# Who issues the transfers of the transposed probabilities: the sync engine or ACT

## What was changed

The function `weights`, with its two waits and eight transfers, moves from the sync engine's program to ACT's. In ACT's program each call stands directly ahead of the next group's exponential. The sync engine keeps keys, queries, tokens and the layers' weights.

```diff
--- before.py
+++ after.py
@@ -525,19 +525,6 @@
                                 for a in range(2):
                                     sp.dma_start(qb[64 * a:64 * a + 64, pair, :], ab[64 * pair:64 * pair + 64, g % 2, a, :]).then_inc(q_dma.sem, 16)
 
-                        def weights(g):
-
-                            sp.wait_ge(o_ready[1].sem, now.count(o_ready[1], g - 1))
-                            sp.wait_ge(p_tr.sem, now.count(p_tr, g))
-                            for r in range(4):
-                                rows = slice(32 * r, 32 * r + 32)
-                                sp.dma_start(tb[rows, r], ptb[rows, 1]).then_inc(t_dma.sem, 16)
-
-                                if r:
-                                    sp.dma_start(tb[32 * r - 32:32 * r, r], ptb[rows, 0]).then_inc(t_dma.sem, 16)
-                                else:
-                                    sp.dma_start(tb[96:128, 4, 0:12], ptb[rows, 0, 4:16]).then_inc(t_dma.sem, 16)
-
                         col = N if not prev else sp.snap((s + 1) % B * N)
 
                         def next_tokens():
@@ -549,12 +536,8 @@
                         if cur:
                             keys(0)
                             queries(0)
-                        if prev:
-                            weights(-1)
-                        if cur:
                             keys(1)
                             queries(1)
-                            weights(0)
                             keys(2)
                             queries(2)
                             next_tokens()
@@ -564,10 +547,8 @@
                             if new_layer is not None:
                                 sp.wait_ge(wo_ready.sem, now.count(wo_ready, -1))
                                 load_out(new_layer)
-                            weights(1)
                             keys(3)
                             queries(3)
-                            weights(2)
                             if next_layer is not None:
 
                                 load_qkv(layer_rows, range(2, QUADS))
@@ -828,6 +809,19 @@
                             act.wait_ge(s_sub.sem, now.count(s_sub, g))
                             nc.scalar.activation(p[:, :], p[:, :], ACT.Exp).then_inc(p_exp.sem, 1)
 
+                        def weights(g):
+
+                            act.wait_ge(o_ready[1].sem, now.count(o_ready[1], g - 1))
+                            act.wait_ge(p_tr.sem, now.count(p_tr, g))
+                            for r in range(4):
+                                rows = slice(32 * r, 32 * r + 32)
+                                act.dma_start(tb[rows, r], ptb[rows, 1]).then_inc(t_dma.sem, 16)
+
+                                if r:
+                                    act.dma_start(tb[32 * r - 32:32 * r, r], ptb[rows, 0]).then_inc(t_dma.sem, 16)
+                                else:
+                                    act.dma_start(tb[96:128, 4, 0:12], ptb[rows, 0, 4:16]).then_inc(t_dma.sem, 16)
+
                         def evacuate_out(g, pairs=(0, 1)):
                             for pair in pairs:
                                 act.wait_ge(o_ready[pair].sem, now.count(o_ready[pair], g))
@@ -871,7 +865,10 @@
                             inverse_norms(0)
                             evacuate(1, range(4))
                         if prev:
+                            weights(-2)
                             exponentials(-1)
+                            if not cur:
+                                weights(-1)
                         if cur:
                             evacuate_v(0, range(1))
                         if prev:
@@ -882,6 +879,9 @@
                             evacuate(2, (0, 1))
                             evacuate_v(0, range(3, TILES))
                             evacuate(2, (2, 3))
+                        if prev and cur:
+                            weights(-1)
+                        if cur:
                             exponentials(0)
                         if prev:
                             evacuate_out(-1)
@@ -903,6 +903,7 @@
                         if prev:
                             scaled()
                         if cur:
+                            weights(0)
                             exponentials(1)
                             evacuate_v(1, range(3, TILES))
                             evacuate_out(0, (0,))
@@ -912,6 +913,7 @@
                             act.wait_ge(xs_done.sem, now.count(xs_done))
                             nc.scalar.activation(xh[:, :], xs[:, :], ACT.Copy).then_inc(x_hi.sem, 1)
                             inverse_norms(3)
+                            weights(1)
                             exponentials(2)
 
                     act.preload_act_table_set("natural_log_exp_and_others")
```

## The computation

```python
def attn_layer(x, Wqkv, qs, ksc, Wo):
    q, k, v = ...                      # x @ Wqkv, split in heads
    q, k = l2norm(q) * qs, l2norm(k) * ksc
    q, k = ...                         # rotated and scaled by position
    out = local_attention(q, k, v)
    return out.transpose(0, 2, 1, 3).reshape(b, n, INNER) @ Wo
...
    sim = jnp.einsum('bhwie,bhwje->bhwij', bq, bk2) * QK_SCALE
    sim = jnp.where(mask, -jnp.finfo(sim.dtype).max, sim)
    attn = jax.nn.softmax(sim, -1)
    out = jnp.einsum('bhwij,bhwje->bhwie', attn, bv2)
...
for i in range(DEPTH):
    x = attn_layer(shift_tokens(x), ...) + x
    x = ffn_layer(shift_tokens(x), ...) + x
```

## Where the time went without the edit

| | |
|---|---|
| time, median of 3 runs | 3580.86 us (3575.13 to 3580.91) |
| the profiled execution: time | 3578.89 us |
| the profiled execution: span | 3577.1 us |
| matrix engine (PE) busy | 3154.9 us (88%) |
| vector engine (DVE) busy | 3164.0 us (88%) |
| ACT busy | 2295.4 us (64%) |
| GpSimd (POOL) busy | 1896.4 us (53%) |
| issues of the probabilities, by the sync engine | x1344, 64.0 KB each, 2.0 us to landing |

### Its profile

One profiled execution on the slowest core, in us unless ns is written; L12 is line 12 of the kernel. 1 busy time (PEld: TensorE's weight loads), 2 busy tenths in 40 slices (PEclk: granted clock), 3 DMA queues, 4 the chain that ended last, 5 costly groups with the idle time before them and its releaser, 6 DMA issues. The chain is left out here.

```text
span 3577.1 us, 72114 instructions
## 1 busy us (share of the span) xinstructions
PE 3154.9 (88%) x25560; PEld 1980.7 (55%) x25560; DVE 3164.0 (88%) x2723; ACT 2295.4 (64%) x3693; POOL 1896.4 (53%) x823
## 2 busy tenths in 40 slices
PE   6768999999999999999956799999999999999996
PEld 3445655555556555555533555555555555555553
DVE  4458999999999999999924899999999999999995
ACT  1146776776777767767712577777776767777773
POOL 4435655556555655556500656555656565556561
PEclk8679999999999999999978999999999999999998
DMA  5434454454454454454411445445445445445442
GB/s 186 150 110 97 97 142 104 99 140 108 97 141 103 103 136 103 109 133 105 99 40 67 92 102 132 114 99 135 113 101 130 114 100 134 111 101 136 114 98 68
DMA packets 273779, 399.12 MB, mean 112 GB/s; under 512 B 75837, under 2 KB 104249, under 8 KB 273721
## 3 DMA queue, kind: packets, MB, share of 16 engines
q1 hardware_dynamic: 273720, 398.48, 45.4%
HBM read 66.34 MB, written 19.92 MB: 24 GB/s over the span
## 5 line engine op out<-in xcount | busy, mean ns | idle before, releaser
L935 POOL TENSOR_TENSOR f_ab<-f_w,f_rn 128x1024 f32<-128x1024 f32 x192 | 644.7, 3358 | 1013.2 <-DVE f_rn L963 1013.2
L953 DVE TENSOR_TENSOR f_w<-f_ab,f_tan 128x1024 f32<-128x1024 f32 x384 | 730.2, 1940 | 49.3 <-ACT f_ab L810 44.8
L930 POOL TENSOR_TENSOR f_u<-f_u 128x512 f32<-128x512 f32 x384 | 662.1, 1742 | 46.5 <-ACT f_u L809 46.5
L932 POOL TENSOR_TENSOR f_w<-f_w,f_ab 128x1024 f32<-128x1024 f32 x192 | 505.2, 2631 | 285.6 <-DVE f_w L953 285.6
L809 ACT ACTIVATE f_u<-ps 128x512 f32<-128x512 f32 x768 | 459.8, 599 | 215.4 <-PE ps L623 190.4
L679 PE MATMUL ps<-f_tb,f_v 128*64 128x160 f32 (+1 forms) x6144 | 456.4, 303 | 133.6 <-DMA f_tb<-f_pt 97.8
L810 ACT ACTIVATE f_ab<-ps,f_pa 128x512 f32<-128x512 f32 x768 | 533.2, 694 | 0.0
L679 PEld LDWEIGHTS ps<-f_tb,f_v 128*64 128x64 f32 x6144 | 409.7, 141 | 214.8 <-issue 134.7
L621 PE MATMUL ps<-f_xh,f_wh 128*128 128x512 f32 x768 | 403.1, 525 | 29.9 <-DMA f_pa<-pa 17.5
L658 PEld LDWEIGHTS ps<-f_kb,f_qb 128*32 128x32 f32 x12288 | 327.6, 111 | 156.6 <-issue 136.9
L658 PE MATMUL ps<-f_kb,f_qb 128*32 128x128 f32 x12288 | 380.2, 276 | 24.6 <-DMA f_qb<-f_ab 24.6
(11 more groups left out here) (169 smaller groups left out, 5023.5 us busy)
## 6 DMA issues: line engine op xcount, KB each, us to landing
f_kb<-f_ab SPq DMA_DIRECT2D x1536, 64.0 KB, 2.0
f_qb<-f_ab SPq DMA_DIRECT2D x768, 128.0 KB, 2.4
f_tb<-f_pt SPq DMA_DIRECT2D x1344, 64.0 KB, 2.0
f_wh<-split_w SPq DMA_DIRECT2D x48, 384.0 KB, 4.3
f_wl<-split_w SPq DMA_DIRECT2D x48, 384.0 KB, 4.4
a_w_raw<-wqkv SPq DMA_DIRECT2D x24, 384.0 KB, 3.9
split_w<-a_w_hi SPq DMA_DIRECT2D x24, 384.0 KB, 2.3
split_w<-a_w_lo SPq DMA_DIRECT2D x24, 384.0 KB, 2.8
```

The costliest lines, as they stand in the source:

```text
L930: nc.gpsimd.tensor_tensor(u[:, 2 * i + 1, :], u[:, 2 * i, :], u[:, 2 * i + 1, :], ALU.add).then_inc(sq_sum[i].sem, 1)
L932: nc.gpsimd.tensor_tensor(w[:, 0:2, :], w[:, 0:2, :], ab[:, k % 2, 0:2, :], ALU.add).then_inc(q_sum.sem, 1)
L935: nc.gpsimd.tensor_tensor(ab[:, k % 2, 0:2, :], w[:, 0:2, :], rn[:, 0:1, :].broadcast_to([128, 2, N]), ALU.mult).then_inc(rope_q.sem, 1)
L953: nc.vector.tensor_tensor(w[:, a:4:2, :], ab[:, k % 2, 1 - a:4:2, :], tan2[:, a:a + 1, :].broadcast_to([128, 2, N]), ALU.mult).then_inc(tu ...
```

## Measured

Run time went up by 26.8%.

The changed kernel takes 4535.78 us (median of 4 runs, 4533.92 to 4538.11) against 3577.99 us before (4 runs, the three above and one more): 1.2678 times as long, with an interval of 1.2658 to 1.2698. That is 957.8 us more, or 19.95 us for each of the 48 passes. Its profiled execution has a span of 4533.5 us.

The account below looks back on a forecast made before the run. The prediction took the vector engine as leading, the matrix engine following and ACT becoming as full as the pass; a net loss of 4 us in each of 48 passes, 192 us, gave about 3770 us, 8 times in 10 between 3540 and 3970.

Parts of the forecast that it names:

- The vector engine leads, the matrix engine follows: Long stages, five passes: vector engine busy 314.5 of 330 us, matrix engine 301.8, ACT 232.9, leaving ACT 19.4 us a pass.
- The change removes some 3 us of delay: Sync engine's order: transpose done at 1005.19, probabilities' second piece issued at 1008.75 after queries; matrix engine idles 1.8 us a pass.
- An issue costs ACT 0.63 us, 20 us a pass: On ACT, 32 added issues a pass at 0.63 us each, 20 us against 19.4 us free.
- ACT becomes as full as the pass, and 4 us a pass are lost net: Issues fill ACT's free time; not all its dependency waits can vanish, so 4 us net over 48 passes, 192 us.
- The exponential is delayed, and the evacuations and inverse norms behind it with it: On ACT, five microseconds of issue precede the exponential, which has 1.2 us slack; vector engine's 4.41 us turn covers part.
- The other side: Issues hold ACT far less than 0.63 us or land in its waits; freed sync engine returns 1.8 us a pass, about 3495 us; faster 0.24.

## Review

### Why the prediction was wrong

The measured time is 4535.78 us, 957.8 us over before. The main cause is that in ACT's fixed order the transfers of the probabilities start long after their data are ready, some 8 to 9 us in three groups of four; ACT's issue time is the smaller part. With ACT issuing nothing, and only two of the four groups held on the sync engine until ACT's program had reached the places where the changed kernel issues them, the kernel took 4239.58 us, 660.5 us over before; the vector engine's waits for the weighed values and for the projection behind them grew by 627 us. With one group given back to the sync engine the changed kernel fell by 421.9 us to 4113.93 us.

- *The vector engine leads, the matrix engine follows.* It held in so far as the vector engine's waits add up to the loss. Its busy time hardly changed (3164.0 and 3131.3 us), and its new waits are 692 us for the weighed values and for the projection behind them; most of the rest, 203 us, is for inverse norms and exponentials from ACT.
- *The change removes some 3 us of delay, because the sync engine is busy with queries when the transpose is done.* That was one group of four. In the kernel before, it was issued 2.97 us after its transpose, the next three 0.07 us after their transpose (1026.53 to 1026.60, 1041.69 to 1041.76, 1058.61 to 1058.68). After the change the delays in one pass are 8.9, 8.8, 7.9 and 1.6 us (1063.62 to 1072.51, 1084.29 to 1093.09, 1109.52 to 1117.40, 1135.53 to 1137.10). So the change didn't remove a delay but made it six to nine microseconds longer in three groups of four. **This is the step that failed**: the prediction looked at when the old issuer was free, and not at what the new issuer's program has between the moment of the data and the place of the issue. The sum has a term for ACT's issue time and none for this lateness, which cost 660.5 us with two groups held and nothing issued by ACT, and 495 to 604 us when the measured cost of the issues is taken from the 957.8.
- *An issue costs ACT 0.63 us, 20 us a pass.* The size held: a median of 0.61 us each, in a row, with the exponential right behind the last. The Trainium skill says in "Perfetto Trace Analysis", under "DMA Instruction — HWDGE (DVE, Sync)", that the sequencer is free for its next instruction only at the end of the interval that the profile shows; the trace agrees, as the exponential started 0.05 us after the eighth issue had ended.
- *ACT becomes as full as the pass, and 4 us a pass are lost net.* The first half is wrong in kind. In 1100 us of the changed kernel ACT computes for 607.1 us and spends 409 issues of 0.61 us, 250 us, together 78%. ACT isn't full; the rest of its time lies in waits for other engines, and the issues delayed work that others waited for all the same. The second half is mis-sized: with idle transfers of the same shapes issued by ACT, and the real ones left with the sync engine, the kernel took 3932.57 us, 353.5 us or 7.4 us a pass, not 4.
- *The exponential is delayed, and the evacuations and inverse norms behind it with it.* It held for the exponentials and inverse norms: the vector engine waited 58.8 us for the first (2.2 before) and 163.2 for the second (17.3 before). For the evacuations of keys and queries it waited no longer (44.1 us, 44.8 before). They became the price where the same 32 issues were put earlier in ACT's order, ahead of them: that wait was 394.2 us, the values were no longer late (13.2 us of idle time in the whole run) and the kernel still took 4041.79 us.
- *The other side: the freed sync engine gives back 1.8 us a pass.* It didn't come. In the changed kernel the matrix engine's idle time ahead of these multiplications rose from 133.6 to 882.7 us. With the issues early in ACT's order the matrix engine's wait for these transfers did nearly vanish (13.2 us of idle time in all), and the time was still 462.7 us over before.

Part of the lateness is the clock. In one pass the matrix engine had 9.37 us without work, its granted clock in the 4.5 us from its next instruction was 0.50, the 1.2 GHz level, and 32 multiplications with the probabilities took 4.32 us instead of 2.29. That is some 2 of the 9.31 us that the vector engine waited there. The Trainium skill's "TensorE: Matmul & The Clock Gate", "Part 1: The HAM clock gate", describes a clock that falls to half when the engine has been idle, and the row agrees: 0.50 after the idle stretch. How much the whole run pays for the clock was not measured by itself.

### What to carry to other kernels

Before an issue (or any instruction) is moved to another engine, find in the trace when its data are ready and what that engine's program will be doing then: the delay is the distance from that moment to the instruction's place in the new order, and it is paid wherever somebody waits for the result. ACT had 29% of idle time in the five passes that the prediction went by, and wasn't free to take 29% more, since the idle time lay where it waited; count the work that has to stand behind the new instructions instead. Small transfers were dear to issue from an engine that computes: eight of 48 to 64 KB held ACT for 5 us, five times its exponential of 1.06 us.

### What the runs showed of the hardware that was not expected

By the medians two issuers slowed each other little: in the changed kernel an issue of ACT took 0.61 us, and 0.84 us at 1122.01, where the sync engine was issuing too; landing went from 2.0 to 2.1 us. With idle issues on ACT the sync engine's issues of the probabilities took 0.59 us, as before. The Trainium skill says in "DMA: Bandwidth & Descriptors", "Issuing engines are not separate DMA queues", that issuing from several engines saves only the time to initiate a transfer, which it calls usually small relative to the transfer itself; here it isn't small, 0.61 us of the 2.1 us from an issue to its landing, and 5 us for eight in a row. And an issue of ACT can overlap with computing that ACT started before it: in the changed kernel at 1117.40 the first issue runs beside the scaling that started at 1117.34 and lasts 0.81 us.
